# Expert matmuls and attention scores as plain fp32 matmuls, with the score clips shared out over three engines

**Profile.** One profiled execution on the slowest core, in us unless ns is written; L12 is line 12 of the kernel. 1 busy time (PEld: TensorE's weight loads), 2 busy tenths in 40 slices (PEclk: granted clock), 3 DMA queues, 4 the chain that ended last, 5 costly groups with the idle time before them and its releaser, 6 DMA issues.

```text
span 496.7 us, 9068 instructions; the slowest of 8 cores (485.3 to 496.7 us)
## 1 busy us (share of the span) xinstructions
PE 392.9 (79%) x3371; PEld 299.2 (60%) x3371; DVE 395.7 (80%) x912; ACT 262.3 (53%) x419; POOL 233.8 (47%) x235
## 2 busy tenths in 40 slices
PE   3879989647886868878888979888898768888771
PEld 2657777536775855556656667666665546656550
DVE  3489999888889765779789887869687756599987
ACT  3424454311333234757667766757676654467672
POOL 1234665435435152626346482826526504466563
PEclk9979999986999985989899998979899998799997
DMA  7901112521112179300000000000000000000000
GB/s 204 285 40 67 43 44 86 183 113 42 54 74 80 48 204 355 122 0 1 3 2 1 1 1 2 3 1 1 1 3 1 3 1 0 1 1 0 0 3 21
DMA packets 9979, 26.05 MB, mean 52 GB/s; under 512 B 816, under 2 KB 2352, under 8 KB 9680
## 3 DMA queue, kind: packets, MB, share of 16 engines
q1 hardware_dynamic: 9936, 25.48, 15.2%
HBM read 16.82 MB, written 8.65 MB: 51 GB/s over the span
## 4 chain that ended last, share of the span: by engine, by line
DVE 39%; PE 31%; issue 16%; POOL 6%; ACT 3%; DVEq 0%; POOLq 0%
PE ps L1388 7%; PE ps L1362 6%; PE ps L1340 5%; DVE probs_first L995 4%; DVE search_halves L1168 4%; DVE probs_second L1002 3%; PE ps L1351 3%; DVE rec L852 2%; DVE xn L355 2%; DVE sa L849 2%; DVE small L1181 2%; DVE small L1184 2%; POOL rstd L344 1%; PE ps L1446 1%; PE ps L1431 1%
## 5 line engine op out<-in xcount | busy, mean ns | idle before, releaser
L555 POOL TENSOR_TENSOR dense<-rot,dense 128x512 fp32r<-128x512 f32 x48 | 61.4, 1281 | 108.6 <-ACT dense L690 108.6
L676 ACT ACTIVATE probs_first<-probs_first 128x1024 f32<-128x1024 f32 x64 | 67.7, 1058 | 44.2 <-DVE probs_first L995 43.3
L995 DVE SCALAR_TENSOR_TENSOR probs_first<-ps,cst 128x1024 f32<-128x1024 f32 x64 | 76.3, 1217 | 10.0 <-PE ps L1362 9.7
L1362 PE MATMUL ps<-dense 32*128 32x512 f32 (+1 forms) x768 | 53.2, 379 | 18.1 <-DVE probs_first L995 10.1
L1002 DVE SCALAR_TENSOR_TENSOR probs_second<-ps,cst 128x1024 f32<-128x1024 f32 x32 | 39.2, 1225 | 28.9 <-PE ps L1362 27.9
L550 POOL TENSOR_TENSOR hl<-h,hh 128x512 fp32r<-128x512 f32 x32 | 41.0, 1284 | 28.0 <-ACT hh L707 27.7
L1362 PEld LDWEIGHTS ps<-dense 32*128 32x128 f32 x768 | 32.3, 191 | 32.5 <-issue 16.5
L682 ACT ACTIVATE probs_second<-probs_second 128x1024 f32<-128x1024 f32 x32 | 33.9, 1060 | 30.7 <-DVE probs_second L1002 30.7
L344 POOL TENSOR_TENSOR rstd<-vareps,minus_half 128x4 f32<-128x4 f32 x24 | 24.4, 1019 | 52.0 <-DVE vareps L332 51.8
L1388 PE MATMUL ps<-probs_first,vx 128*32 128x256 f32 x512 | 45.6, 431 | 0.8 <-ACT ot L773 0.8
L384 PE MATMUL ps<-cst,xn 128*128 128x128 f32 x96 | 16.3, 294 | 26.8 <-DVE xn L355 18.0
(11 more groups left out here) (186 smaller groups left out, 1071.4 us busy)
## 6 DMA issues: line engine op xcount, KB each, us to landing
expert_weights_split<-halves SPq DMA_DIRECT2D x16, 512.0 KB, 2.8
raw<-w_dram SPq DMA_DIRECT2D x2, 2048.0 KB, 11.1
w1h<-expert_weights_split SPq DMA_DIRECT2D x4, 512.0 KB, 12.1
w1l<-expert_weights_split SPq DMA_DIRECT2D x4, 512.0 KB, 14.0
w2h<-expert_weights_split SPq DMA_DIRECT2D x4, 512.0 KB, 13.5
w2l<-expert_weights_split SPq DMA_DIRECT2D x4, 512.0 KB, 15.3
cst<-consts_dram SPq DMA_DIRECT2D x1, 897.5 KB, 8.6
fh<-ints_dram SPq DMA_DIRECT2D x1, 576.0 KB, 16.8
```

The costliest lines, as they stand in the source:

```text
L555: pool.tensor_tensor(slots(r, LO), rot[:, r % 2, :], slots(r, HI).bitcast(F32), ALU.subtract).then_inc(a_lo, 1)
L676: act.activation(p, p, ACT.Exp, scale=12.0 ** -0.5).then_inc(a_p, 1)
L995: dve.scalar_tensor_tensor(probs_first[:, k % 2, 2 * pair:2 * pair + 2, :, :].rearrange("p q i t -> p (q i) t"), ps[:, 2 + 2 * pair:4 + 2 ...
L1362: mm = pe.matmul(dst(q), dense[rows, ring, kp, KEY + j, keys], dense[rows, ring, qp, at:at + 2, queries], start=(i == 0), stop=(i == 2))
```

**Starting point.**

| what | before |
|---|---|
| time, median of 3 runs | 499.68 us (496.09 to 500.24) |
| span of the profiled execution, slowest core | 496.7 us (cores 485.3 to 496.7) |
| granted TensorE clock, that core | 0.920 |
| busy: PE, DVE, ACT, POOL | 392.9, 395.7, 262.3, 233.8 us |
| attention at steady state, 215 to 380 us: PE busy | 144.6 of 165 us (38.71 + 34.08 + 36.28 + 35.57) |
| the same stretch: DVE busy | 134.2 of 165 us (36.84 + 34.89 + 30.32 + 32.17) |
| the same stretch: ACT, POOL busy | 111.0, 85.1 us |
| first and last start of the first score clips | 190.2, 400.9 us |
| expert stage, 440 to 480 us: PE, DVE busy | 32.7, 37.3 of 40 us |
| chain that ended last, by engine | DVE 39%, PE 31%, issue 16%, POOL 6%, ACT 3% |

**Computes.**

```python
# x: (16, 256, 128); every layer reads layernorm(x) and adds to x
x = x + wkv_mixer(layernorm(x))                 # exp, decayed running sums, sigmoid gate
x = x + silu_ffn(layernorm(x))                  # hidden 384, integer weights / 127

Qc, Kc, V = 16 heads of 8 through a latent of 32; Qr, Kr = rope parts of 4 (Kr shared by the heads)
scores = jnp.einsum('bhqd,bhkd->bhqk', concat([Qc, rope(Qr)]), concat([Kc, rope(Kr)]))
scores = jnp.clip(scores, -80.0, 80.0)
scores = jnp.where(causal, scores, -jnp.inf)
x = x + softmax(scores / sqrt(12)) @ V @ W_O

logits = jnp.einsum('bld,ed->ble', layernorm(x), gate_weight)        # 8 experts
kth_val = jnp.sort(logits.reshape(-1))[4 * 128 * 6 - 1]               # over all tokens
gates = logits * (logits >= kth_val)
h = gelu(jnp.einsum('bld,ehd->bleh', layernorm(x), w1) + b1, approximate=True)   # hidden 512
x = x + einsum('blde,ble->bld', jnp.einsum('bleh,edh->blde', h, w2) + b2, gates)
```

**Patch.** Scores and experts use one plain fp32 matmul in place of three fp32r matmuls, so the high and low copies of the rotated blocks, of the expert weights and of the gelu go, and with them the split through DRAM: both weight tensors are loaded straight to where they are used. DVE writes the rotated blocks directly into the ring, which has four places instead of three.

The scores of one k are now three blocks of 128 x 128 per head. The full (unmasked) block is computed first; ACT copies it from PSUM, POOL clips it in SBUF, ACT takes its exponential. Only then do the two diagonal blocks go into the same banks, where DVE clips and masks them in two instructions. In the expert stage ACT takes over the copies of turned expert outputs that DVE made between search rounds, five gated products are taken earlier, and the search rounds have two or three half slots of expert work between them instead of three.

```diff
-RING = 3
+RING = 4
...
-            def hidden_low_part(c):
-                pool.wait_ge(m_hi, c + 1)
-                pool.tensor_tensor(hl[:, c % 4, :], h32[:, c % 2, :], hh[:, c % 4, :].bitcast(F32), ALU.subtract).then_inc(m_lo, 1)
-
-
-            def low_half(r):
-                pool.wait_ge(a_hi, r + 1)
-                pool.tensor_tensor(slots(r, LO), rot[:, r % 2, :], slots(r, HI).bitcast(F32), ALU.subtract).then_inc(a_lo, 1)
+            def clip_full(k):
+                pool.wait_ge(a_full, k + 1)
+                p = probs[:, k % 2, :, FULL]
+                pool.tensor_scalar(p, p, -CLIP, CLIP, ALU.max, ALU.min).then_inc(a_bounded, 1)
...
             def phase3(s, par):
                 for m in range(MACROS):
-                    if live(s):
-                        for p in steps_at(m):
-                            low_half(s * STEPS + p)
+                    if live(s - 1):
+                        clip_full((s - 1) * MACROS + m)
...
-            def exp_first(k, pair):
-                act.wait_ge(a_cl, 3 * k + pair + 1)
-                p = probs_first[:, k % 2, 2 * pair:2 * pair + 2, :, :].rearrange("p q i t -> p (q i t)")
-                act.activation(p, p, ACT.Exp, scale=12.0 ** -0.5).then_inc(a_p, 1)
-
-
-            def exp_second(k):
-                act.wait_ge(a_cl, 3 * k + 3)
-                p = probs_second[:, k % 2, :, :, :].rearrange("p q i t -> p (q i t)")
-                act.activation(p, p, ACT.Exp, scale=12.0 ** -0.5).then_inc(a_p, 1)
-
-
-            def high_half(r):
-                n = r // SIDES
-                act.wait_ge(a_qk, r + 1)
-                if n >= RING:
-                    act.wait_ge(a_s, 3 * HALVES * (n - RING + 1))
-                act.activation(slots(r, HI), rot[:, r % 2, :], ACT.Copy).then_inc(a_hi, 1)
+            def copy_full(k):
+                act.wait_ge(a_s, 3 * k + 1)
+                if k >= 2:
+                    act.wait_ge(a_av, k - 1)
+                act.activation(probs[:, k % 2, :, FULL].rearrange("p (q i) t -> p q i t", i=2),
+                               ps[:, 2:6, 0:T].rearrange("p q (i t) -> p q i t", i=2), ACT.Copy).then_inc(a_full, 1)
+
+
+            def exp_full(k):
+                act.wait_ge(a_bounded, k + 1)
+                p = probs[:, k % 2, :, FULL]
+                act.activation(p, p, ACT.Exp, scale=SCALE).then_inc(a_p, 1)
+
+
+            def exp_diagonal(k, pair):
+                act.wait_ge(a_cl, 2 * k + pair + 1)
+                p = probs[:, k % 2, 4 * pair:4 * pair + 4, DIAG]
+                act.activation(p, p, ACT.Exp, scale=SCALE).then_inc(a_p, 1)
...
                     act.wait_ge(m_w1, i + 1)
-                    if i >= 2:
-                        act.wait_ge(m_lo, i - 1)
-                    act.activation(h32[:, i % 2, :], ps[:, 2 + i % 2, :], ACT.Gelu_apprx_tanh, bias=vec[:, V_B1 + i:V_B1 + i + 1]).then_inc(m_gelu, 1)
-                    act.wait_ge(m_gelu, i + 1)
                     if i >= 4:
                         act.wait_ge(m_w2, i - 3)
-                    act.activation(hh[:, i % 4, :], h32[:, i % 2, :], ACT.Copy).then_inc(m_hi, 1)
+                    act.activation(he[:, i % 4, :], ps[:, 2 + i % 2, :], ACT.Gelu_apprx_tanh, bias=vec[:, V_B1 + i:V_B1 + i + 1]).then_inc(m_gelu, 1)
...
-                        exp_first(k, 0)
+                        copy_full(k)
+                    if live(s - 1) and k >= 1:
+                        exp_diagonal(k - 1, 1)
                     if live(s) and s > 1 and m == 1:
                         copy_v(s, par)
-                    if live(s - 1):
-                        exp_first(k, 1)
                     if m % 2 and is_seq(n):
                         copy_oT(n)
                     if m == (3 if s < NT else 1) and live(s - 4):
                         copy_logits(s - 4)
-                    if live(s):
-                        high_half(s * STEPS + steps_at(m)[0])
                     if live(s - 1):
-                        exp_second(k)
-                    if live(s) and m % 2 == 0:
-                        high_half(s * STEPS + steps_at(m)[1])
+                        exp_full(k)
+                        exp_diagonal(k, 0)
+                    if (s, m) == (NT, MACROS - 1):
+                        exp_diagonal(k, 1)
...
             def rotate(r):
                 dve.wait_ge(a_proj, r + 1)
-                if r >= 2:
-                    dve.wait_ge(a_lo, r - 1)
+                if r // SIDES >= RING:
+                    dve.wait_ge(a_s, 3 * HALVES * (r // SIDES - RING + 1))
                 at = C_TABQ if r % SIDES else C_TABK
-                dve.tensor_tensor(rot[:, r % 2, :].rearrange("p (k t) -> p k t", k=HALVES),
+                dve.tensor_tensor(slots(r),
                                   ps[:, project_bank(r), :].rearrange("p (k t) -> p k t", k=HALVES),
...
+            limits = cst[:, C_LIM:C_LIM + 2 * P].unsqueeze(1).broadcast_to([P, 4, 2 * P])
+
+
+            def clip_diagonal(k, pair):
                 if k >= 2 and pair == 0:
                     dve.wait_ge(a_av, k - 1)
-                dve.wait_ge(a_s, 3 * k + pair + 1)
-                dve.scalar_tensor_tensor(probs_first[:, k % 2, 2 * pair:2 * pair + 2, :, :].rearrange("p q i t -> p (q i) t"),
-                                         ps[:, 2 + 2 * pair:4 + 2 * pair, :].rearrange("p q (i t) -> p (q i) t", i=2), -CLIP, first_limits,
-                                         ALU.max, ALU.min).then_inc(a_cl, 1)
-
-
-            def clip_second(k):
-                dve.wait_ge(a_s, 3 * k + 3)
-                dve.scalar_tensor_tensor(probs_second[:, k % 2, :, :, :].rearrange("p q i t -> p q (i t)"), ps[:, 2:6, 0:T], -CLIP, second_limits,
+                dve.wait_ge(a_s, 3 * k + pair + 2)
+                dve.scalar_tensor_tensor(probs[:, k % 2, 4 * pair:4 * pair + 4, DIAG],
+                                         ps[:, 2 + 2 * pair:4 + 2 * pair, :].rearrange("p q (i t) -> p (q i) t", i=2), -CLIP, limits,
                                          ALU.max, ALU.min).then_inc(a_cl, 1)
...
-                    if live(s - 1):
-                        clip_first(k, 0)
                     if m % 2 == 0 and is_seq(n - 1):
                         add_blocks(n - 1)
-                    if live(s - 1):
-                        clip_first(k, 1)
                     if live(s):
                         rotate(s * STEPS + steps_at(m)[0])
                     if live(s - 1):
-                        clip_second(k)
+                        clip_diagonal(k, 0)
+                        clip_diagonal(k, 1)
...
-            def turned_expert(e):
-                dve.wait_ge(m_turn, e + 1)
-                dve.tensor_copy(yT[:, e, :, :].rearrange("p n c -> p (n c)"), ps[:, (1, 6)[e % 2], :]).then_inc(m_yT, 1)
...
-            def scores(k, dst, keys, queries, signals):
-                ring, j = k // HALVES % RING, k % HALVES
-                for i, (kp, qp) in enumerate(((HI, HI), (HI, LO), (LO, HI))):
+            def scores(k, q, dst, keys, queries):
+                ring, rows = k // HALVES % RING, slice(SLOT * q, SLOT * q + SLOT)
+                at = QUERY + HALVES * (k % HALVES)
+                return pe.matmul(dst, dense[rows, ring, KEY + k % HALVES, keys], dense[rows, ring, at:at + 2, queries],
+                                 start=True, stop=True)
+
+
+            def full_scores(k):
+                pe.wait_ge(a_qk, SIDES * (k // HALVES) + 2 + k % HALVES)
+                if k >= 1:
+                    pe.wait_ge(a_cl, 2 * k)
+                for q in range(4):
+                    mm = scores(k, q, ps[:, 2 + q, 0:T].rearrange("p (i t) -> p i t", i=2), slice(0, P), slice(P, T))
+                mm.then_inc(a_s, 1)
+
+
+            def diagonal_scores(k):
+                pe.wait_ge(a_full, k + 1)
+                for b in range(2):
                     for q in range(4):
-                        rows = slice(SLOT * q, SLOT * q + SLOT)
-                        at = QUERY + HALVES * j
-                        mm = pe.matmul(dst(q), dense[rows, ring, kp, KEY + j, keys], dense[rows, ring, qp, at:at + 2, queries],
-                                       start=(i == 0), stop=(i == 2))
-                        if i == 2 and q in signals:
+                        block = slice(b * P, (b + 1) * P)
+                        mm = scores(k, q, ps[:, 2 + q, :].rearrange("p (i b t) -> p i b t", i=2, b=2)[:, :, b, :], block, block)
+                        if b and q % 2:
                             mm.then_inc(a_s, 1)
-
-
-            def first_scores(k):
-                pe.wait_ge(a_lo, SIDES * (k // HALVES) + 2 + k % HALVES)
-                if k >= 1:
-                    pe.wait_ge(a_cl, 3 * k)
-                scores(k, lambda q: ps[:, 2 + q, :].rearrange("p (i t) -> p i t", i=2), slice(0, P), slice(0, T), (1, 3))
-
-
-            def second_scores(k):
-                pe.wait_ge(a_cl, 3 * k + 2)
```

(153 more changed lines are left out.)

2 lines of the change are left out of this document (removed).

**Predicted.** PE and DVE together were taken to bound attention, half of the run. Gains of 13 us in attention, 6 in the feed-forward layer, 2 at attention's start and zero for experts made 499.7 - 21, about 479 us, range 463 to 494.

**Effect.** Slower: a run takes 4.1% more time than it did.

The changed kernel takes 519.55 us (median of 4 runs, 515.08 to 522.87) against 498.02 us of the kernel before (496.09 to 500.24): a ratio of 1.0409, with an interval of 1.0333 to 1.0486. It is slower by 4%, where 479 us were forecast.

The account below looks back on a forecast made before the run.

Parts of the forecast that it names:

- the loop of a group: Attention, each group: full scores 0.5 us, ACT's copy 1.06, diagonal scores 0.9, two clips 2.44 and hand-overs, about 5.3 us.
- PE's 6.0 us: Attention: PE's own work per group, about 5.7 us plus 0.3 for dearer scores, stays above the 5.3 us loop.
- a gain of 13 us: Attention: groups of 6.0 to 6.1 us, in place of 6.5, take 13 us off the run.
- The prediction's rival: Attention: POOL's clip costs 6.4 us, POOL needs about 8.5 us a group, time about 545 us; slower by over 1%: 0.08.
- the first layers: Without POOL's splits, some 6 us come back in the feed-forward layer and 2 at attention's start.
- The price of POOL's clip: Attention: POOL clips at its cast's rate, 692 ns per 512 columns, not its 128-column tensor-scalar's, 794 ns.
- PE's dearer scores: Attention: four fp32 passes in place of three make the scores dearer by an estimated 0.3 us a group.
- A fp32 expert matmul: Expert stage: each matmul of 512 columns goes from 0.69 to an estimated 0.87 us.
- The lengths of a group: Attention: 6.5 us a group before the change, 6.0 to 6.1 us after it.
- A mis-sized term: the expert stage: Expert stage: 64 dearer matmuls add 11 us on PE; freed waits and unhindered search give most back, so counted zero.

**Why the prediction was wrong.**

**The main cause.** The kernel became slower because the clip of the unmasked score block sits on POOL, where it takes 3.63 us, in the middle of ACT's in-order queue. Attention went from 223.4 to 270.5 us. With that clip left out it takes 211.6 us and the kernel is 8% faster than before; with the clip moved to DVE, where it takes 0.70 us, attention takes 212.0 us. So the clip's place costs 59 us of attention, more than all else in the change gains, some 42 us (11.8 in attention, 21.3 ahead of it, 9.2 behind it).

**The step that failed: the loop of a group.** The prediction listed the new loop as full scores, ACT's copy, diagonal scores and two DVE clips, 5.3 us, with PE's 6.0 us above it, and so a gain of 13 us. It followed the chain through the PSUM banks only and left POOL out: the clip entered the sum at nothing, and only as a rival where POOL itself would be overloaded. The ring that sets the pace goes through ACT and POOL: copy 1.02, POOL's clip 3.63, exponential of the full block 1.06, exponential of a diagonal half 1.05, copy of weighed values 0.36, together 7.1 us, and some groups add ACT's other copies or POOL's normalising of 4.2 us ahead of the clip; the mean was 8.1 us. ACT's wait behind the clip summed to 102.7 us. An exponential that does not need POOL stood behind one that does. PE, with nothing to do in these waits, was busy 77% of attention at a mean granted clock of 0.87, against 89% at 0.94 with the clip left out, and its matmuls there were busy 209.1 against 188.9 us; how much of the loss came by way of the clock was not taken apart.

**The wait was larger than the work.** The prediction's rival had POOL overloaded: 6.4 us a clip by the rate of a 128-column tensor-scalar, 8.5 us of POOL a group, 545 us. That sum is short by its own terms: 32 groups of 8.5 us in place of 207 us, less the 8 us of the first layers, make about 557. Its direction came true, its price and mechanism did not: the clip took 3.63 us and POOL was busy 168.5 of 270.5 us. With POOL's work unchanged and the full block's exponential moved one group later on ACT, attention fell to 233.9 us. That recovers 36.6 of the 59 us. The other 22 stayed, with the weighing waiting 23.0 us for exponentials; clips delayed by POOL's normalising are the likely cause, but no run took the normalising away, and the later place of the exponential may have had a part in it.

**The price of POOL's clip.** The prediction treated it as hidden unless it ran at 6.2 ns a column, with the cast's 1.35 ns at the other end; it is 3.54 ns (3626 / 1024). The Trainium skill, "GPSIMD Engine Reference", section 3.1, gives about 2.6 cycles an element for a two-input operation and about 1.8 in the best case, at 1.2 GHz. By the larger of the two, 1024 columns would come to an estimated 2.2 us; this clip, with one input and two constants, took 3.63 us, and the measurement decides.

**What was right.** PE's dearer scores were put at 0.3 us a group: with the clip left out, the score matmuls are busy 63.1 us against 53.2, so 0.31 us a group; in the changed kernel itself, at the lower clock, they are busy 71.5 us. A fp32 expert matmul was put at 0.87 us and takes 0.86 at a granted clock of 1.00. And the 13 us forecast for attention is close to what it gives with the clip left out: 223.4 - 211.6 = 11.8 us. The lengths of a group behind it were both too short: from start to start it was 6.8 us before, not 6.5, and 6.3 with the clip left out, not 6.0 to 6.1. Even so the whole sum was off: with the clip left out the kernel took 458 us, not 479, mostly by the two terms that follow.

**A mis-sized term: the first layers.** 6 us in the feed-forward layer and 2 at attention's start were forecast from POOL's lost splitting work; 11.5 and 1.9 came, and 7.9 in the mixer layer, for which nothing was counted, 21.3 us in all. The mechanism was right: with the same POOL work put back on idle data, and no split weights moved through DRAM, the first score moved from 167.2 to 186.4 us, with the two layers' windows 99.0 and 69.0 us long, as before. The prediction counted one instruction of one layer, and that one too low: DVE's normalising there fell from 22.7 to 11.8 us in all. In the mixer layer a DVE instruction on only 128x4 elements takes 550 ns in the mean, and 161 to 1235, beside POOL's casts and subtractions, and 158 in the mean without them. The Trainium skill, "SBUF — State Buffer", section "Who interferes with whom", says that a DVE instruction with two SBUF inputs contends with a POOL instruction that reads SBUF, and that one in a two-port mode shuts POOL out, or is shut out by it, for a whole instruction. The trace agrees that they hold each other up: 550 and 158 ns for that instruction, 877 and 498 ns for the normalising.

**A mis-sized term: the expert stage.** No gain was counted, and 9.2 us came. The matmuls got dearer as forecast, but PE's busy time from the first expert matmul to the end rose by only 5.6 us, from 61.8 to 67.4, not by 11. The stretch ahead of the search went from 22.9 us at a granted clock of 0.80 to 18.2 us at 0.95 with PE busy throughout, and the search from 49.0 to 40.3 us. With POOL's 32 subtractions put back, on other data, the search takes 44.1 us and the whole stage 81.9 us, against 84.8 before and 75.6 in the changed kernel: 6.3 of the 9.2 us come back with POOL's work. The other 2.9 were not taken apart.

**What to carry to other kernels.**

Before work is handed to a slower idle engine, write out the ring that it joins, with every queue that is in order: a wait in one queue holds up all that stands behind it, also what needs nothing from the slow engine. An idle share says nothing about that; here POOL was idle 38% of attention and still set its pace. And price the move by a row of the same operation on that engine, or by timing it alone, before counting it as hidden; the engine that was to be relieved did the same clip in 0.70 us. Work taken off POOL was worth more here than its own path showed, since DVE instructions beside it got shorter.

**What was not expected of the hardware.**

POOL needs 3626 ns for a two-constant clip of 128x1024 fp32 in SBUF, DVE 697 ns for the same instruction, and 1219 ns for its clip of 128x1024 out of PSUM. POOL's clip hardly varied, 3621 to 3633 ns over 32 instances. And POOL's splitting work, on which no instruction of the first two layers waited, had made those layers some 19 us longer: the first score moved from 167.2 to 186.4 us when it was put back.
